# Edge sums of a relational graph layer, by 16-node window or by chunk of 128 edges

### Which function is being tuned?

```python
x1 = layernorm(x + blocks(x))
weight = einsum('rb,bio->rio', w_comp, bases)        # 32 relations from 8 bases, 512 x 512
msg = einsum('ni,rio->rno', x1, weight)[etype, src] * norm
out = segment_sum(msg, dst, num_segments=1250) + h_bias
x = layernorm(x1 + out)
```

### Which lines change?

There are no windows in the last stage any more. Each tile takes 20 consecutive chunks from its first one on, whatever its edges. For a chunk ("slot") the gathered rows are stationary (4 pieces of 128 features) and the coefficients, 8 bases x 16 nodes, move, so that the result comes out transposed. Each slot has its own nodes: they begin at the chunk's first destination, which VectorE reads from a table into a register, and VectorE adds the bank of 128 x 512 into YT at that offset. There are three YT buffers, cleared by GpSimd. The 32 base products of the tile before are issued two at a time after slots 4 to 19. Loops for chunks that span over 16 nodes or lie past 20 slots are there and have no trips with these inputs. ScalarE does only the square roots of this stage. The prologue works out one table instead of two, and the offsets. VectorE no longer waits for all bases before the first coefficients.

```diff
-    CHP = CH + 4
-    RW, RU = NT * JW, 4
-    NS = 4
+    SL = -(-(-(-E // (P * NT)) + 2) // 4) * 4      # 20
+    RG = 5
+    CHP = CH + SL
+    YW = TR + WD + 3
...
 gpsimd
-            for st in range(NS):
-                window(st, st, None)
-            with pool.Fori(0, RW // NS - 1) as wq:
-                for st in range(NS):
-                    window(NS * wq + NS + st, st, NS * wq + st + 1)
+            def gather(T, j, first):
+                q, r = divmod(SL * T + j, RG)
+                if r == 0:
+                    pool.tensor_copy(idx[:, q % 2, :], ed[:, 0, ds(first + j, RG)]).then_inc(s["rg_idx"], 1)
+                    pool.wait_ge(s["rg_idx"], q + 1)
+                if q:
+                    pool.wait_ge(s["rg_ps"], SL * T + j - RG + 1)
+                pool.indirect_dma_start(G[:, r, :], None, x1_dram,
+                                        bass.IndirectOffsetOnAxis(ap=idx[:, q % 2, r:r + 1], axis=0)
+                                        ).then_inc(s["rg_in%d" % r], 16)
+            for T in range(NT):
+                first = entry(pool, T, FIRST, CH)
+                for j in range(SL):
+                    gather(T, j, first)
+                    if T == 0 and j in (RG - 1, 2 * RG - 1):
+                        pool.memset(YT[1 + j // RG], 0.0).then_inc(s["yt_zero"], 1)
+                    if 2 <= T < NT - 1 and j == RG - 1:
+                        pool.wait_ge(s["rel_ps"], T - 1)
+                        pool.memset(YT[(T + 1) % 3], 0.0).then_inc(s["yt_zero"], 1)
+                x1, x2, xb = entry(pool, T, X1, XMAX), entry(pool, T, X2, XMAX), entry(pool, T, XBEFORE, XMAX)
+                pool.wait_ge(s["rg_ps"], SL * T + SL)
+                extra_gathers(T, first, xb, x1, 0)
+                extra_gathers(T, first, xb + x1 - 1, x2, 1)
...
 tensor
-                mm(bk, CO[:, st, 0, :], G[:, st, 0, :], True, False)
+            def slot(T, j):
+                q, r = divmod(SL * T + j, RG)
+                B, jj = divmod(SL * T + j, 4)
+                if jj == 0:
+                    pe.wait_ge(s["rg_coef"], B + 1)
+                pe.wait_ge(s["rg_in%d" % r], 16 * (q + 1))
+                if B:
+                    pe.wait_ge(s["rg_acc"], SL * T + j - 3)
+                for k in range(KC):
+                    last = mm(bank(jj)[:, k * P:(k + 1) * P], G[:, r, k * P:(k + 1) * P], CO[:, B % 2, jj, :])
+                last.then_inc(s["rg_ps"], 1)
+            share = -(-BS * KC // (SL - 4))              # 2
+            for T in range(NT):
+                for j in range(SL):
+                    slot(T, j)
+                    if T and j >= 4 and (j - 4) * share < BS * KC:
+                        times_bases(T - 1, (j - 4) * share, min((j - 3) * share, BS * KC))
+                x1, x2, xb = entry(pe, T, X1, XMAX), entry(pe, T, X2, XMAX), entry(pe, T, XBEFORE, XMAX)
+                extra_slots(xb, x1)
+                extra_slots(xb + x1 - 1, x2)
+            times_bases(NT - 1, 0, BS * KC)
...
 vector
+            def accumulate(T, j, first):
+                pos = dve.value_load(tabp[0:1, ds(CHP * T + j + first, 1)], min_val=0, max_val=TR)
+                to = YT[T % 3][:, :, ds(pos, WD)]
+                if j == 0:
+                    dve.wait_ge(s["yt_zero"], T + 1)
+                dve.wait_ge(s["rg_ps"], SL * T + j + 1)
+                if SL * T + j:
+                    dve.wait_ge(s["rg_acc"], SL * T + j)
+                dve.tensor_tensor(to, to, bank(j % 4).rearrange("p (r n) -> p r n", n=WD), ALU.add
+                                  ).then_inc(s["rg_acc"], 1)
+            for T in range(NT):
+                for b in range(SL // 4):
+                    if b < SL // 4 - 1:
+                        coefficients(T, b + 1, first)
+                    for j in range(4 * b, 4 * b + 4):
+                        accumulate(T, j, first)
+                    if b == 1 and T >= 2:
+                        finish(T - 2)
+                extras(T, first, xb, x1, 0)
+                extras(T, first, xb + x1 - 1, x2, 1)
+                if T < NT - 1:
+                    first = entry(dve, T + 1, FIRST, CH)
+                    offsets(T + 1)
+                    coefficients(T + 1, 0, first)
```

More of the change, by code:

```diff
@@ L271, in graph_kernel @@
         bases = arena[:, 0:BS * KC * D].rearrange("p (b k d) -> p b k d", b=BS, k=KC)
[L272 to L277, removed]
+        YT = [arena[:, BS * KC * D:BS * KC * D + KC * BS * YW].rearrange("p (r n) -> p r n", n=YW)]
+        o = 0
+        for _ in range(2):
+            YT.append(take(KC * BS * YW).rearrange("p (r n) -> p r n", n=YW))
+        G = take(RG * D).rearrange("p (s d) -> p s d", s=RG)
+        CO = take(2 * 4 * P).rearrange("p (s j c) -> p s j c", s=2, j=4)
+        OH = take(4 * WD).rearrange("p (j n) -> p j n", j=4)
+        tabp = w3f[0:1, 0:NT * CHP].bitcast(I32)
+        assert NT * CHP <= KC * D
+        COX = w3f[:, KC * D:KC * D + P]
+        OHX = w3f[:, KC * D + P:KC * D + P + WD]
+        unc = w3f[:, KC * D + P + WD:KC * D + P + WD + 1]
+        nd = w3f[:, 2 * KC * D:2 * KC * D + 2 * CHP].rearrange("p (u c) -> p u c", u=2)
         hb = w3f[0:TR, 2560:2560 + D]
         fo = w3f[0:TR, 3072:3072 + 2 * D].rearrange("p (s d) -> p s d", s=2)
-        idx = sb("idx", [P, NS, RU], I32)
+        idx = sb("idx", [P, 2, RG], I32)
+        idxx = sb("idxx", [P, 1], I32)
+        posi = work[0:CW, 5300:5300 + CHP].bitcast(I32)
         ln0 = w3f[0:TR, 5120:5632]
         names = """edge_in edge_rows edge_cols_ps edge_cols chunk_mm chunk_out chunk_in iotas tri_ready
-        win_count win_prefix win_tab tab_out tab_in cond_in cond_emb cond_h1 cond_e cond_h cond_c ct_ready
+        win_count win_prefix win_tab tab_out tab_in tstart cond_in cond_emb cond_h1 cond_e cond_h cond_c ct_ready
         csp_ready condS_in wf_in wsp_ready wstack_out cf_idx cf_in coef_done
@@ L326, in ln_base, with entry @@
             return NT + NLN * i
[L329 to L331 removed]
+        FIRST, UNITS_BEFORE, UNITS, X1, X2, XBEFORE = range(TW)
+        XMAX = NT * 8 * CH
+        def entry(eng, w, c, hi=CW * CH):
+            return eng.value_load(tabc[0:1, ds(TW * w + c, 1)], min_val=0, max_val=hi)
         @block.sync
@@ L476, in _ @@
                              ).then_inc(s["base_in"], 16)
-            with sp.Fori(0, NT) as t:
+            for t in range(NT):
                 sp.wait_ge(s["out_ready"], t + 1)
-                sp.dma_start(out_r[:, ds(t, 1), :], fo[:, 0:1, :]).then_inc(s["out_done"], 16)
-            sp.wait_ge(s["out_done"], 16 * NT + 16)
+                sp.dma_start(out_r[:, t, :], fo[:, t % 2, :]).then_inc(s["out_done%d" % (t % 2)], 16)
+            for u in range(2):
+                sp.wait_ge(s["out_done%d" % u], 16 * (NT // 2))
         @block.gpsimd
@@ L562, in window @@
[L562 to L582, removed]
-                    pool.sem_inc(s["gate"], 1)
-                    for j in range(RU):
-                        gather(st, "rg_xin", j)
@@ new lines, in extra_gathers @@
+            def extra_gathers(T, first, xbefore, trips, which):
+                with pool.If(trips > 1), pool.Fori(1, trips) as k_:
+                    c = nc.s_assert_within(first + ((k_ - 1) >> 3) + (SL if which else 0), 0, CHP - 1)
+                    u = xbefore + k_
+                    pool.wait_ge(s["rgx_ps"], u)
+                    pool.tensor_copy(idxx[:, :], ed[:, 0, ds(c, 1)]).then_inc(s["rgx_idx"], 1)
+                    pool.wait_ge(s["rgx_idx"], u)
+                    pool.sem_inc(s["gate"], 1)
+                    pool.indirect_dma_start(G[:, 0, :], None, x1_dram,
+                                            bass.IndirectOffsetOnAxis(ap=idxx[:, 0:1], axis=0)
+                                            ).then_inc(s["rgx_in"], 16)
+                    pool.wait_ge(s["rgx_ps"], u + 1)
@@ L787, in _ @@
             last.then_inc(s["cond_h1"], 1)
[L789 to L794, removed]
+            pe.wait_ge(s["win_count"], 1)
+            mm(bank(7)[0:CW, 0:1], tri[0:CW, 0:CW], tc_[0:CW, 8:9])
+            mm(bank(7)[0:CW, 1:2], tri[0:CW, 0:CW], tc_[0:CW, 9:10]).then_inc(s["win_prefix"], 1)
             pe.wait_ge(s["cond_h"], 1)
@@ L1058, in times_bases @@
-            def times_bases(T):
-                pe.wait_ge(s["yT_sb"], JW * T + JW)
-                pe.wait_ge(s["rel_read"], T + 1)
-                for b in range(BS):
-                    for k in range(KC):
-                        last = mm(bank(4)[0:TR, :], YT[:, k, b, 0:TR], bases[:, b, k, :], b + k == 0,
-                                  b == BS - 1 and k == KC - 1)
-                last.then_inc(s["rel_ps"], 1)
-            def tile(T, before):
-                later = before is not None
-                regs = entries(T, 0)
-                if later:
-                    transposes(before, JW - 2, before * JW + JW - 3)
-                window(T, 0, *regs, before * JW + JW - 1 if later else None)
-                regs = entries(T, 1)
-                if later:
```

(152 more changed lines are left out.)

175 lines of the change are left out of this document (47 added, 128 removed).

### What did one profiled run look like?

How to read it: one execution, slowest core, us unless ns; L and a number is a source line. 1 busy time by engine, 2 the same in 40 slices (tenths; PEclk the granted TensorE clock), 3 DMA queues, 4 the chain that set the end, 5 groups by cost and what they waited for, 6 DMA issues and landing times. The chain is left out here.

```text
span 2720.7 us, 38738 instructions
## 1 busy us (share of the span) xinstructions
PE 2431.9 (89%) x12160; PEld 1757.5 (65%) x12161; DVE 1122.2 (41%) x2458; ACT 799.8 (29%) x1415; POOL 489.2 (18%) x583
## 2 busy tenths in 40 slices
PE   1778599999989999989999998999997799999998
PEld 0677388886568887658888666888854344444443
DVE  7778734334543333554333454333354111121111
ACT  0111244442234444114444212444411111121111
POOL 4556550000000000000000000000000634445441
PEclk9988699999999999999999999999999899999999
DMA  1211010011000003000001200000241633444431
GB/s 21 83 28 29 3 15 12 12 53 57 23 25 12 8 4 105 12 28 13 12 12 35 72 20 27 12 4 12 94 131 38 190 101 102 129 123 128 116 107 42
DMA packets 88460, 139.36 MB, mean 51 GB/s; under 512 B 21104, under 2 KB 46601, under 8 KB 88182
## 3 DMA queue, kind: packets, MB, share of 16 engines
q0 software_dynamic: 25376, 66.25, 9.1%
q1 hardware_dynamic: 62965, 71.68, 9.0%
HBM read 122.12 MB, written 18.08 MB: 52 GB/s over the span
## 5 line engine op out<-in xcount | busy, mean ns | idle before, releaser
L769 PE MATMUL ps<-hbuf 128*125 128x125 bf16 (+2 forms) x4100 | 753.6, 342 | 97.7 <-DVE hbuf L1416 42.8
L769 PEld LDWEIGHTS ps<-hbuf 128*125 128x125 bf16 (+2 forms) x4100 | 527.3, 176 | 233.7 <-issue 129.0
L1331 DVE CUSTOM_DVE_ANT_0 hbuf<-ps,arena 125x1250 f32<-125x1250 f32 x160 | 233.4, 1459 | 334.7 <-PE ps L769 334.7
L569 POOL CAST idx<-ed 128x4 int32 x80 | 17.1, 214 | 1891.2 <-issue 1724.1
L655 ACT ACTIVATE hbuf<-hbuf,small 125x1250 f32<-125x1250 f32 x160 | 214.2, 1339 | 340.9 <-DVE small L1336 340.9
L769 PE MATMUL ps<-arena 128*125 128x512 f32 x640 | 277.3, 594 | 9.0 <-ACT arena L739 9.0
L558 POOL DMA_INDIRECT hbuf<-x_dram,idx x250 | 247.9, 992 | 117.6 <-POOL idx L569 62.0
L769 PE MATMUL ps<-y_hi,w_hi 128*128 128x500 f32 (+1 forms) x576 | 214.2, 372 | 13.2 <-DVE y_lo L1260 11.0
L769 PEld LDWEIGHTS ps<-arena 128*125 128x125 f32 x640 | 119.4, 188 | 161.0 <-issue 149.6
L667 ACT ACTIVATE hbuf<-ps 125x1250 f32<-125x1250 f32 x160 | 194.6, 1216 | 45.2 <-PE ps L934 44.4
L769 PE MATMUL ps<-y_hi,w_lo 128*128 128x500 f32 (+1 forms) x576 | 206.1, 358 | 0.0
(11 more groups left out here) (177 smaller groups left out, 2745.5 us busy)
## 6 DMA issues: line engine op xcount, KB each, us to landing
xs<-x_dram SPq DMA_DIRECT2D x4, 2500.0 KB
x_dram<-xs SPq DMA_DIRECT2D x40, 250.0 KB
w<-in_L_gnn_m_w SPq DMA_DIRECT2D x8, 1024.0 KB
arena<-in_L_gnn_bases SPq DMA_DIRECT2D x8, 1024.0 KB
hbuf<-in_L_gnn_wq SPq DMA_DIRECT2D x16, 256.0 KB
hbuf<-in_L_gnn_wk SPq DMA_DIRECT2D x16, 256.0 KB
hbuf<-in_L_gnn_wv SPq DMA_DIRECT2D x16, 256.0 KB
w<-in_L_gnn_wo SPq DMA_DIRECT2D x4, 1024.0 KB
```

The costliest lines, as they stand in the source:

```text
L569: pool.tensor_copy(idx[:, st, :], ed[:, 0, ds(first, RU)]).then_inc(s["rg_idx"], 1)
L769: return pe.matmul(o_, l_, r_, start=start, stop=stop)
L1331: dve.tensor_tensor_reduce(out=S[0:TR, t % 2], in0=ps_s[0:TR, 0:N], in1=Lb[:, t, :], scale=1.0, scalar=-3.0e38, op0=ALU.add, op1=ALU.max, ...
```

### How long did it take before?

| what | value |
|---|---|
| median time of 3 runs | 2717.94 us |
| the profiled execution, span | 2720.7 us |
| PE, busy in the span | 2431.9 us (89%) |
| DVE / ACT / POOL, busy in the span | 1122.2 / 799.8 / 489.2 us |
| first index copy of the last stage | at 2112.1 us |
| first edge-sum product of the last stage | at 2121.75 us, after 22.2 us in which PE idled; its first six instructions took 5.40 us |
| 2200 to 2600 us, PE busy | 376.2 of 400 us, granted clock 0.97 to 1.00 |
| prologue, operations for the second table on DVE | 51.1 to 58.4 us |
| gap between two gathers on POOL | 0.30 us; after an index copy 0.8 us |

### What was predicted before the run?

TensorE was taken to bound the last stage: 3.5 us less a tile, 32 us over nine tiles, plus tile 0 and prologue savings, together about 42 us, giving 2676 us, range 2630 to 2715 us.

### Did it help?

The kernel now needs 1.5% less time.

The changed kernel takes 2677.92 us, the median of 4 runs (2675.57 to 2679.77), against 2717.93 us before; the ratio is 0.9848 (95% interval 0.9834 to 0.9862), 40.0 us less. The profiled execution has a span of 2674.4 us, 46.3 us under that of before.

What follows compares the result with a forecast made beforehand.

Steps and rivals of the forecast that it cites:

- TensorE's work falls from 58.4 to 47.5 us a tile: Last stage: without transposes and closing products, with edge sums of about 20 us, TensorE's work falls from 58.4 to 47.5 us.
- a hole of 6 us at each tile: Tile border: GpSimd waits for the last slot before gathering, about 7.5 us, of which base products cover 1.7 us.
- the first four slots come at the gathers' 1.3 us: Start of each tile, after the hole: the first four slots are paced by gathers at 1.3 us each.
- The counter-case, a lower clock behind each hole: Last stage: each hole lowers TensorE's clock, some 5 us more a tile, kernel near 2725 us; chance of slower 0.13.
- tile 0 starts 5 us earlier, the prologue gives 4 us: Tile 0 skips waiting for last base matrices (about 5 us); prologue's second table (7.3 us) gives way to about 3 us.

### Why the prediction came out, and where its reasons failed

The kernel went from 2717.9 to 2677.9 us, where 2676 us were forecast, and a tile that was forecast at 54.5 to 55 us takes 54.65 us. The reasons were partly wrong, and their errors cancelled: that the number was met so closely is luck.

**The main cause of the 40 us is the spreading of the base products,** which multiply the summed rows of a tile by the bases and stood in one bunch of 27.6 us before. The prediction gave the gain to less work on TensorE and did not name the spreading. The kernel before with its base products spread between its windows takes 2672.7 us, 46.8 us less than the 2719.5 us of the kernel before beside it, with TensorE busy for 400 of 400 us. The changed kernel with its base products in one bunch takes 2737.2 us, 18 us more than the kernel before (2719.4 us beside it). The new form of the edge sums by itself, as it stands, adds nothing to the spreading: 2677.9 us with both. Its smaller work pays once GpSimd no longer waits at each tile's end: 2634.6 us, 38 us below the old form with spread products.

What the bunch did in the kernel before is seen in its trace. It held up two engines. GpSimd stood still for 17 to 21 us each time, its buffers full. VectorE finished a tile only after the bunch and made the coefficients for the fifth window after that: 15.7 of the 19.3 us that edge sums waited in 400 us were for such coefficients, 3.4 us for gathers. Still, the gathers were close behind, and in four of eight tiles the window ahead of the next bunch waited for its rows as well. The run that spread the products also moved the finishing a tile later, so how the gain divides between the two engines is not shown.

**Step "TensorE's work falls from 58.4 to 47.5 us a tile", counted as a gain in full: this is the step that failed, and it was mis-sized at both ends.** The sum takes the whole time of a tile before as work, though the groups of instructions that it was read from show 20.3 us of idle time in 350 us, and busy times hold stretches at the lower clock and modelled ends. Counted in instructions at full clock, a tile before is 52.9 us of work, and 5.7 us of its 58.6 us were idle time or low clock. After, it is 45.2 us, as 128-column instructions came at 0.111 us each and not at the 0.125 us taken from the transposes. So 7.7 us of work are saved, not 10.9. Nor did work count in full before: with three quarters of the transposes and copies taken out the kernel before gained 9.4 us in all (2709.05 against 2718.42 us), as TensorE then waited longer. Where the products are spread it does count: each slot's products issued twice cost 139 us.

**Step "a hole of 6 us at each tile": the place is right, the parts are not.** A tile after loses 9.4 us beside its work, where the prediction had 7 to 7.5. From the last slot of a tile to the first of the next it put 7.5 us and found 5.7 (2310.33 to 2316.03 us): issue and landing of a gather were added up as 4.7 us and took 3.46 together. So the hole at the border is 3.8 us. A second one of 2.5 to 2.9 us was missed: the clearing of a YT buffer, 3.96 us on GpSimd, was priced as GpSimd's work only, but it stands before the gather of the sixth slot. With the clearing moved behind the thirteenth gather that hole was gone, and the kernel took 2656.0 us. With GpSimd's wait at the border taken out the clearing's hole and a part of the first closed, 2634.6 us. What is left at the border, 3.3 us, ends with VectorE's coefficients, behind its register loads, two branches and the offsets.

So the two errors cancelled: 7.7 us less work and 3.7 us more lost time make a tile 4.0 us shorter, where 10.9 less and about 7.4 more were forecast to make it 3.5 us shorter.

**Step "the first four slots come at the gathers' 1.3 us": right in the changed kernel.** Five slots took 6.2 to 6.7 us there, and gathers 1.25 us apart allow 5.9.

**The counter-case, a lower clock behind each hole, came true and cost less.** It was priced at 5 us a tile (nine times that on 2676 us would be 2721 us, not the 2725 us given). In the changed kernel the clock was at 0.50 for two to three microseconds behind the border hole, where the slots are paced by gathers, so it cost under 1 us. Behind the second hole it fell in three of seven tiles, and cost 1.6, 3.0 and 1.7 us. With the gathers run on past the border, where nothing else holds the slots back, it cost 1.7 us or more at four of seven borders and next to nothing at three.

**Step "tile 0 starts 5 us earlier, the prologue gives 4 us": nothing of it is seen, and another term made it good.** The first product that counts edges in the prologue came 5.4 us earlier (71.65 instead of 77.02 us). The last stage's first index copy came 3.4 us earlier (2108.7 instead of 2112.1 us), but that is within the scatter: in three kernels with the prologue of before it came between 2104.4 and 2112.1 us, in six with that of after between 2106.6 and 2112.9 us. The first edge-sum product came 7.1 us after that copy instead of 9.6. Tile 0, with two clearings between its gathers and a border behind it, took all of this back: the first base products start at 2160.8 us in both. The end gave 14 us that were not forecast: from the start of the base products of tile 8 to those of tile 9 it was 54.8 us before and 40.8 us after. The two belong together. A tile's base products now begin after the fifth slot of the next tile and no longer after its first window, so the border, the first slots and the second hole lie ahead of tile 0's and no longer between the last two. The profiled executions thus differ by 3.4 - 3.3 + 8 x 3.98 + 14.0, which is 46 us, as their spans do.

### What carries over to other kernels?

When a long bunch of products stands between bursts that feed on gathers, the buffers fill early in the bunch and the gathering engine stops, and whatever waits for the bunch's end, as the finishing of a tile here, holds up what its engine does next. Before rewriting the bursts, cut the bunch and lay its pieces between them: here that was worth 46.8 us, with nothing else changed but the buffers and the order that it needs. And count work as instructions at full clock, not as busy time of groups, or a starved engine looks like a bound one; after a rewrite, look at each border between tiles for a wait that stops the engine that fetches, and for housekeeping set in front of a fetch.

### What did the runs show of the hardware?

- fp32 products of 128 columns, each with its own weight load, ran back to back at 0.111 us an instruction; four products (0.89 us) cost what one of 512 columns costs (0.855 us), 4% more. The weight loads thus add next to nothing.
- After waits of like length TensorE's granted clock was not always the same. In the kernel before, the six instructions of a window took 4.54 us behind a wait of 1.96 us (2317.69 us, granted clock 0.55 to 0.59 in the first 4 us) and 2.84 us behind one of 1.89 us (2435.32 us). In the changed kernel it was at 0.50 behind a wait of 2.69 us, from 2435 to 2441 us, and at 1.00 behind one of 2.91 us (2327.46 us).
- A clearing on GpSimd stretched a VectorE operation. Timeline of the kernel after:

```profile
2053.55 4.06 DVE L1219 TENSOR_SCALAR xs<-hbuf,small 125x512 f32<-125x512 f32 x1
```

```profile
2053.39 3.94 POOL L549 MEMSET arena<- 128x4608 f32 x1 [1652.19 <-PE ps L741]
```

The same operation took 0.55 us elsewhere. The Trainium skill, page "GPSIMD Engine Reference", section "1. Specifications", says that the two engines share SBUF interfaces, with contention for VectorE instructions in a 2-port mode or with two SBUF inputs. The trace shows such contention for this tensor_scalar; in which mode it ran no row says. A product of two SBUF inputs under another clearing (2301.02 us in the kernel with the gathers run on, clearing from 2298.49 to 2302.43 us) took its usual 0.69 us, so for that kind the measurement shows no contention, unlike the page.
